# The row maxima of an attention in 48 steps in place of 64

### Which function is being tuned?

```python
att = jnp.einsum('bhgtd,bhsd->bhgts', qg, k) * scale
att = jnp.where(causal[None, None, None, :, :], att, -jnp.inf)
att = jax.nn.softmax(att, axis=-1)
out = jnp.einsum('bhgts,bhsd->bhgtd', att, v)
...
# mixture of experts: rank of each token within its expert, and its slot
pos = jnp.cumsum(onehot, axis=0) - 1
xb = jnp.zeros((E, CAP + 1, Hd), x.dtype).at[eid, pos].set(h_rep)
```

### What does the change do?

For the two short shapes (i = 0 and i = 1) the steps of two neighbouring head pairs, j and j + 1 with j even, become one: the products of j + 1 go beside those of j in the same two banks, 2 x 128 or 2 x 256 columns wide, and one reduce reads all four segments and writes four maxima. Steps i = 2 and i = 3 stay. The loops still count s from 0 to 63; a step that isn't in `live` returns at once, and `turn` numbers those that are left. The products of the feed-forward stay at their values of s. RANKS goes from 12 to 16, which is the same turn, number 12.

```diff
-            RANKS = 12
+            RANKS = 16
+            live = [s for s in range(STEPS) if s % NT > 1 or s // NT % 2 == 0]
+            turn = {s: n for n, s in enumerate(live)}
+
+            def heads_of(s):
+
+                return 2 if s % NT < 2 else 1
...
-                        if s >= 3:
-                            pe.wait_ge(*mx_rd.to(s - 2))
+                        if s not in turn:
+                            return
+                        n, wide = turn[s], (i + 1) * P
+                        if n >= 3:
+                            pe.wait_ge(*mx_rd.to(n - 2))
                         if s == RANKS and doC:
                             ranks()
                         if s == RANKS + 3 and doC:
                             pe.wait_ge(*C_read.to(2))
                         for par in range(2):
-                            to = 2 * (s % 3) + par
-                            pe.matmul(psum[:, to, 0:(i + 1) * P], qst[:, j, i * P:(i + 1) * P],
-                                      kst[:, par, j // 2, 0:(i + 1) * P], start=True, stop=True)
-                            ins = pe.matmul(psum[:, to, i * P:(i + 1) * P], identb[:], causal[:], start=False, stop=True,
-                                            skip_group_check=True)
+                            to = 2 * (n % 3) + par
+                            for q in range(heads_of(s)):
+                                pe.matmul(psum[:, to, q * wide:(q + 1) * wide], qst[:, j + q, i * P:(i + 1) * P],
+                                          kst[:, par, (j + q) // 2, 0:wide], start=True, stop=True)
+                                ins = pe.matmul(psum[:, to, (q + 1) * wide - P:(q + 1) * wide], identb[:], causal[:], start=False,
+                                                stop=True, skip_group_check=True)
                         ins.then_inc(*mx_mm.up(1))
...
                     if doA:
-                        pe.wait_ge(*mx_rd.to(STEPS))
+                        pe.wait_ge(*mx_rd.to(len(live)))
...
                     def maximum(s):
 
                         j, i = s // NT, s % NT
-                        dve.wait_ge(*mx_mm.to(s + 1))
-                        to = 2 * (s % 3)
-                        dve.tensor_reduce(negmax[:, i, 2 * j:2 * j + 2], psum[:, to:to + 2, 0:(i + 1) * P], AX.X,
+                        if s not in turn:
+                            return
+                        to, q = 2 * (turn[s] % 3), heads_of(s)
+                        dve.wait_ge(*mx_mm.to(turn[s] + 1))
+                        dve.tensor_reduce(negmax[:, i, 2 * j:2 * j + 2 * q].rearrange("p (q a) -> p a q", a=2),
+                                          psum[:, to:to + 2, 0:q * (i + 1) * P].rearrange("p a (q t) -> p a q t", q=q), AX.X,
                                           ALU.max, negate=True).then_inc(*mx_rd.up(1))
```

### What did one profiled run look like?

How to read it: one execution, slowest core, us unless ns; L and a number is a source line. 1 busy time by engine, 2 the same in 40 slices (tenths; PEclk the granted TensorE clock), 3 DMA queues, 4 the chain that set the end, 5 groups by cost and what they waited for, 6 DMA issues and landing times. The chain is left out here.

```text
span 1198.0 us, 12343 instructions
## 1 busy us (share of the span) xinstructions
PE 825.7 (69%) x4364; PEld 463.9 (39%) x4364; DVE 692.4 (58%) x1392; ACT 365.8 (31%) x571; POOL 416.4 (35%) x507
## 2 busy tenths in 40 slices
PE   5266855988889788797978879677773358507820
PEld 2132323453346434443564444236332136305610
DVE  6393034797664789676558885744525842503426
ACT  2004820206822230483304128620310211203412
POOL 1002500206723136375211636721163112263743
PEclk9697986999999899898989999889886669658975
DMA  2793123000013101001120000020610000007875
GB/s 70 253 302 116 45 87 84 1 3 20 36 56 95 57 21 68 15 35 47 60 76 18 25 9 28 36 66 18 249 36 0 1 0 1 20 15 218 190 192 192
DMA packets 75686, 85.70 MB, mean 72 GB/s; under 512 B 15301, under 2 KB 60352, under 8 KB 75620
## 3 DMA queue, kind: packets, MB, share of 16 engines
q1 hardware_dynamic: 66568, 76.98, 20.2%
q0 software_dynamic: 8192, 6.74, 3.0%
q10 hardware_dynamic: 864, 1.18, 0.3%
HBM read 43.10 MB, written 42.92 MB: 72 GB/s over the span
## 5 line engine op out<-in xcount | busy, mean ns | idle before, releaser
L1086 DVE TENSOR_REDUCE negmax<-psum 128x2 f32<-128x256 f32 (+3 forms) x256 | 193.4, 816 | 27.7 <-PE psum L687 26.1
L955 POOL TENSOR_SCALAR_AFFINE_SELECT probs<-probs 128x256 f32<-128x256 f32 x256 | 143.1, 584 | 170.2 <-ACT probs L841 167.8
L841 ACT ACTIVATE probs<-psum 128x1024 f32<-128x1024 f32 x128 | 125.0, 1038 | 218.6 <-PE psum L698 217.9
L685 PE MATMUL psum<-kst,qst 128*128 128x128 bf16 (+3 forms) x512 | 119.1, 305 | 61.9 <-DMA qst<-probs 36.4
L938 POOL TENSOR_TENSOR rsB<-veB,mhalf 128x4 f32<-128x4 f32 (+1 forms) x32 | 27.4, 856 | 244.8 <-DVE veB L457 244.8
L971 POOL DMA_INDIRECT slots_d<-routed,idx x96 | 93.9, 978 | 47.6 <-issue 27.7
L718 PE MATMUL psum<-probs,vaug 128*32 128x512 f32 (+3 forms) x1024 | 86.5, 482 | 26.6 <-POOL probs L955 19.3
L687 PE MATMUL psum<-causal,identb 128*128 128x128 bf16 x512 | 99.3, 222 | 0.0
L685 PEld LDWEIGHTS psum<-kst,qst 128*128 128x128 bf16 x512 | 50.3, 99 | 123.6 <-issue 55.0
L698 PE MATMUL psum<-qst,kst 128*128 128x512 bf16 (+2 forms) x384 | 75.2, 327 | 23.8 <-ACT probs L841 14.9
L963 POOL TENSOR_TENSOR big<-big,z 128x512 f32<-128x512 f32 (+1 forms) x24 | 30.6, 1276 | 109.4 <-ACT z L827 70.4
(11 more groups left out here) (236 smaller groups left out, 1407.2 us busy)
## 6 DMA issues: line engine op xcount, KB each, us to landing
heads_d<-hout SPq DMA_DIRECT2D x32, 256.0 KB, 2.0
probs<-in_we SPq DMA_DIRECT2D x20, 384.0 KB, 6.5
acc_d<-x SPq DMA_DIRECT2D x3, 2176.0 KB, 17.1
qst<-probs SPq DMA_DIRECT2D x42, 128.0 KB
probs<-acc_d SPq DMA_DIRECT2D x7, 512.0 KB, 7.7
slots_d<-x SPq DMA_DIRECT2D x1, 3468.0 KB, 17.8
big<-slots_d SPq DMA_DIRECT2D x32, 96.4 KB, 5.2
kst<-probs SPq DMA_DIRECT2D x42, 64.0 KB
```

The costliest lines, as they stand in the source:

```text
L685: pe.matmul(psum[:, to, 0:(i + 1) * P], qst[:, j, i * P:(i + 1) * P], kst[:, par, j // 2, 0:(i + 1) * P], start=True, stop=True)
L841: act.activation(probs[:, at + par, 0:OWN], pflat[:, 1024 * par:1024 * par + OWN], ACT.Exp, scale=SCALE).then_inc(*sc_exp.up(1))
L955: pool.affine_select(out=blocks, in_=blocks, compare_op=ALU.is_ge, fill=0.0, base=0, pattern=[[0, 2], [1, P]], channel_multiplier=-1).then ...
L1086: dve.tensor_reduce(negmax[:, i, 2 * j:2 * j + 2], psum[:, to:to + 2, 0:(i + 1) * P], AX.X, ALU.max, negate=True).then_inc(*mx_rd.up(1))
```

### What were the times without the change?

| | us |
|---|---|
| median of 3 runs | 1203.15 (1201.09 to 1208.41) |
| the profiled execution, its own time | 1199.77 |
| its span in the profile | 1198.0 |
| TensorE (PE) busy | 825.7 (69%) |
| VectorE (DVE) busy | 692.4 (58%) |
| GpSimd (POOL) busy | 416.4 (35%) |
| ScalarE (ACT) busy | 365.8 (31%) |
| the maximum's reduces (L1086), 256 of them | 193.4 busy |
| scores for the maximum (L685, L687), 512 each | 119.1 and 99.3 busy |

### What was predicted before the run?

VectorE was taken to limit the maximum phase most of the time; gains of 2.9 us against losses of 2.5 us summed to -0.4 us, so 1202.5 us was predicted, no measurable change, range 1197 to 1209 us.

### Faster or slower?

Run time stayed within half a per cent, up by 0.45%.

The kernel with the change took 1207.55 us (median of 22 runs, 1201.73 to 1212.31), the kernel before 1201.56 us (22 runs beside them, 1196.1 to 1208.41). The ratio is 1.0045, with a 95% interval of 1.003 to 1.0061: slower by about 5.4 us. The profiled execution has a span of 1208.5 us, against 1198.0 before. Of these 10.5 us, 3.5 lie ahead of the first maximum phase: its first reduce starts at 50.47 us before and at 54.00 after, in code that the change doesn't touch. Times of stages are therefore counted from the first reduce of the phase (or from the first copy of the logits, in the iteration without attention), not from the span's start.

What follows compares the result with a forecast made beforehand.

Steps and rivals of the forecast that it cites:

- The gain forecast for the pairing: Four maximum phases, 16 of 64 instructions dropped: 1.0 us in the first, 0.6 us in each other, 2.9 us.
- That VectorE limits the maximum phase, and that an instruction less saves about 62 ns: Maximum phase: VectorE is the limit most of the time; each streamed reduce costs 62 ns beside 1.06 ns per element.
- That the 62 ns might belong to the reduced segments, so that nothing is gained: Opposite case: no pairing gain, indices slip 4 us unhidden in three iterations, 1214 us; slower by over 1%: 0.04.
- That the indices come later and go through GpSimd's queue: Ranks at step 16: indices some 4 us later; scatters precede GpSimd's products, and the down products wait for the last.
- The size of that loss: Moved routing: about 0.5 us in each of two iterations, about 1.5 us in the one without attention, 2.5 us together.
- the rival: Theory 2 of the experiments: wide steps themselves cost, by later hand-overs between TensorE and VectorE; no chance given.

### Why was the prediction wrong?

The kernel became slower, by a ratio of 1.0045 (1.003 to 1.0061), 1207.55 us against 1201.56. The forecast was no change, 1202.5 us. The main cause of the loss is the move of the rank computation from step 12 to step 16, which came with the pairing because step 12 no longer existed. With the ranks moved alone, in the kernel with 64 steps, the time was 1.0066 of before (1.0043 to 1.0089), 7.9 us. With the pairing kept for all but two pairs of heads and the ranks at step 12 it was 1.0007 (0.9979 to 1.0034). The gain forecast for the pairing, 2.9 us, less the 7.9 us measured for the move gives a loss of 5.0 us; 5.4 were measured.

- **That VectorE limits the maximum phase, and that an instruction less saves about 62 ns: right.** The prediction summed 1.0 us for the first phase and 0.6 us for each of the others, 2.9 us. The first phase went from 48.30 to 47.18 us from its first reduce to the copy of the maxima. In the second phase, from the first down product on, where TensorE had waited under 0.4 us and the clock was full in both profiles, eight reduces fewer took 27.60 us in place of 28.07, 59 ns each. The whole kernel agrees but doesn't prove the sum: with the pairing in the two unrouted phases alone it took 0.9984 of before (0.9965 to 1.0002), and the change against the ranks moved alone, 1.0045 against 1.0066, is 0.0021, or 2.5 us, which is within the noise of the two ratios.
- **That the 62 ns might belong to the reduced segments, so that nothing is gained: wrong.** Reduces of four segments took 0.69 us for 512 elements and at most 1226 ns for 1024, as those of two segments did. (The prediction's terms for this side, 12 us on 1203.15, give 1215 us and not 1214.)
- **That the indices come later and go through GpSimd's queue: the right mechanism.** They came 3.1 and 4.5 us later in the two maximum phases with routing (the 3.1 with a fuller clock ahead of them than before, 1.00 against 0.96). The first scatters stand before the fifth and sixth product of the feed-forward in that queue, and TensorE's first down product needs the sixth. With all scatters put behind the sixth product, ranks still at step 16, the kernel took 0.9963 of before (0.9939 to 0.9987), and the same order of scatters in the kernel with 64 steps took 1.0002 (0.9983 to 1.0021).
- **The size of that loss: the step that failed.** The prediction put it at 0.5 us in each routed phase and 1.5 us in the iteration without attention, 2.5 us in all. With the ranks moved alone the first down product came 2.8, 2.3 and 2.0 us later at these three places, and the stages grew by 3.5, 2.3 and 2.0 us, 7.8 in all. The prediction set the indices' delay at 4 us and took 3.7 us of slack off it, the time that they had lain ready before the first scatter. The slack was right; the delay was 5.3 us in the third phase and 5.2 in the fourth, and GpSimd needed another 1.2 and 0.8 us from the late indices to the first scatter, which the prediction put at nothing. That gives 2.8 and 2.3 us. In the change itself the first down product came 0.6, 1.6 and 2.0 us later. The 0.6, in the third phase, is flattered by the clock, which was 1.00 up to that product and 0.96 before; with the same code in that phase and a clock of 0.94 it came 2.3 us later. A second part of the step failed too: what the 48 steps gain ahead of the down products is lost when TensorE then stands still for them, 3.81 and 3.23 us in place of 1.26 and 1.06.
- **What the prediction left out: the clock behind the wait.** In the profiled execution with the change, six us behind the 3.23 us of waiting ran at a granted clock of 0.52, that is at 1.2 GHz nearly throughout. VectorE then starved, in the one stage where it is the limit. From the first down product to the copy of the maxima the change took 27.91 and 28.95 us; where the clock held behind a wait the same stage took 26.63 and 26.78, and with 64 steps 27.74. So a stage that could have been up to 1.1 us shorter was 0.2 and 1.2 us longer. It isn't certain in each execution: behind the six waits of over 3 us that the profiles hold in this place of the routed phases, the next six us had 0.74 and 0.52 (the change), 0.72 and 1.00 (the ranks moved alone), and 0.55 and 1.00 (the change with the ranks put back in the iteration without attention). The Trainium skill, "TensorE: Matmul & The Clock Gate", Part 1, says that the point at which the gate switches varies from run to run, since what watches the activity runs freely and isn't tied to the kernel. The traces agree that it varies; no run here shows the reason.
- **What the clock adds to the time.** The mean granted clock of every execution was recorded. In nine of the 22 with the change it was 0.855 or less, and their median is 1210.2 us; the other 13 have 1206.7, still 5.2 over before. None of the 58 executions of before beside the experiments was under 0.859. With the ranks moved alone it was 0.862 to 0.867 in all 12, no lower than before, and the loss was there all the same. So most of the loss doesn't need a lower mean clock; in four executions of ten a lower one goes together with some 3.5 us more. The mean doesn't say where in the program the clock was low.
- **Where the rival stands.** That wide steps by themselves cost is refuted for the phases without routing by the 0.9984 of the pairing there alone (0.9965 to 1.0002), and for the kernel with all scatters last by that pair: 1.0002 with 64 steps, 0.9963 with 48. It is not refuted for routed phases with the scatters in their old order: with the ranks back at step 12 and the pairing there, the time was 1.0007 (0.9979 to 1.0034), where 0.996 to 0.999 had been expected; a small cost of the pairing there is neither shown nor excluded.

What stays open: of the 5.4 us, the iteration without attention is shown to take 1.9 by its stage (66.93 to 68.86 us); putting only its ranks back gave 1.0025 in place of 1.0045. How the rest divides between the stall and the clock is not settled. A pairing with the ranks at exactly the old time and no side effect was not found: with the third and fourth pairs of heads unpaired the indices still came 2.9 and 2.8 us late, a fall of the clock came up ahead of the down products, and the profile shows 2.9 us lost up to them in each routed phase. That the clock is the whole reason of these 2.9 us was not tested, nor whether the pairing brings the fall about.

### What carries over to other kernels?

When a loop is renumbered, list all that hangs on its step numbers. Here a side computation that moved by four steps because its own step had gone cost 0.66% when it was moved alone, 7.9 us against the 2.9 us that the renumbering was to gain. The price of a delay is not only the delay less the slack of its first consumer: add what lies between the two once the slack is gone (0.8 to 1.2 us here), follow the in-order queue of that consumer to the product that the busiest engine needs, and compare with the time at which that engine will get there, which the change may itself bring forward. A side task whose input may be late belongs behind the urgent work in its queue, if nothing urgent then waits behind it in turn: with all scatters last the routed phases got shorter, but the iteration without attention took 5.6 us more, since a norm waited behind them.

### What did the runs show of the hardware that was not expected?

- The reduces from PSUM on VectorE took the same time with two segments and with four: 678 to 693 and 673 to 692 ns for 512 elements for each partition, 1211 to 1225 and 1205 to 1226 ns for 1024. In a gapless stream 37 of them had a fixed part of 62 ns each beside 1.06 ns for an element, though a single one of 256 elements takes 410 ns: the 37 durations add up to 30.5 us in a stretch of 27.85, so they overlap, and the duration of one overstates what a merge saves.
- The same wait does not always bring the same clock. Behind 3.23 us of waiting TensorE ran at 0.52 for six us in one execution and at 1.00 in another. Behind 2.4 to 2.5 us of waiting for a gate it stayed at 1.00 in the kernel before and fell to 0.59 for six us in the kernel with the third and fourth pairs of heads unpaired. In one execution the third and fourth maximum phases, with the same code in them and about the same wait (3.84 and 3.23 us), took 72.82 us with two stretches of low clock and 68.51 us with the full clock up to the last microsecond: 4.3 us, when the change as a whole is worth 5.4.
